# Reordering the last three half batches between attention and experts

## The diff under test

Half 5 starts 8 steps earlier, and its scatters come at rel 50 instead of 66, so that all 8 lie inside the last group. The sums of the first 12 heads of halves 6 and 7 make one trip through DRAM together. For the last group's heads, half 6 no longer makes that trip: VectorE takes the reciprocal of the sums straight from the output tile in step 12 of the last group, and SyncE copies its rows into place before the loads of x and of the rows. The first half of half 6's projection is put into the last step of the last group. Four of the ups go from ScalarE to VectorE, which makes both parts of them (`up_both`); others are made later. In the tail the orders of VectorE, ScalarE and GpSimd change, and the arithmetic that finds each tile's expert and row is shorter. The loads of wu 0 and 1 move from group 12 to group 13.

```diff
@@ -104,7 +104,7 @@
 
 def first_step(h):
 
-    return STEPS * (2 * h + 3) + 14
+    return STEPS * (2 * h + 3) + 14 - 8 * (h == INSIDE - 1)
 
 
 def halves_at(i, c, last=INSIDE):
...
@@ -124,7 +125,7 @@
...
-    return order
+    return order + ([("op", INSIDE, c - LAST_OP)] if i == GROUPS - 1 and c >= LAST_OP else [])
...
@@ -435,23 +439,45 @@
...
+            def load_rc(h, heads):
 
...
+                        [some, DH, BLK])).then_inc(rt["end_rc_in" if h == INSIDE + 1 else "rc_in"], 16)
+
+            def return_recips(h):
+
+                b, u = divmod(h, 2)
+                sp.wait_ge(rt["recip_ready"], h + 1)
+                sp.dma_start(dram["recips"][b, u].rearrange("h (a s) -> (h a) s", s=sums.shape[1]), sums[:]).then_inc(rt["recip_stored"], 16)
+                sp.wait_ge(rt["recip_stored"], 16 * (h + 1))
+                load_rc(h, H)
+
+            def last_recips():
+
+                heads, cols = H - HPG, H * BLK // P
+                parts = heads * BLK // cols
+                for u in range(2):
+                    sp.wait_ge(o_stored[u], FREE + 16 * OUTS * (GROUPS - 1))
+                    sp.dma_start(sums_end[0:parts, u], dram["sums"][B - 1, u, 0:heads].rearrange("h (a s) -> (h a) s", s=cols)).then_inc(rt["sums_in"], 16)
+                sp.wait_ge(rt["recip_ready"], INSIDE + 1)
+                for u in range(2):
+                    sp.dma_start(dram["recips"][B - 1, u, 0:heads].rearrange("h (a s) -> (h a) s", s=cols), sums_end[0:parts, u]).then_inc(
+                        rt["recip_stored"], 16)
+                sp.wait_ge(rt["recip_stored"], 16 * (INSIDE + 2))
+                sp.wait_ge(rt["chosen_ready"], INSIDE)
+                sp.wait_ge(rt["ms_ready"], 2 * INSIDE)
+                load_rc(INSIDE, heads)
+
+            def load_last_rows(h, recips):
+
+                sp.wait_ge(rt["last_recip_ready"], h - INSIDE + 1)
+                for head in range(HPG):
+                    at = (HPG + head) * DH
+                    sp.dma_start(rc(h)[at:at + DH, 1, :], recips[2 * DH * head + DH:2 * DH * (head + 1), :]).then_inc(
+                        last_rc_in[h - INSIDE], 16)
...
-                h = (i - 3) // 2 if i % 2 and i >= 3 else None
+                h = (i - 3) // 2 if i % 2 and 3 <= i < GROUPS - 1 else None
                 if i == GROUPS - 1:
-                    sp.wait_ge(o_stored[1], FREE + 16 * OUTS * i)
-                    load_sums(INSIDE + 1, INSIDE, 12)
-                    sp.wait_ge(rt["ms_ready"], 2 * INSIDE)
-                    return_recips(INSIDE + 1, INSIDE, 12)
+                    last_recips()
+                if h == INSIDE - 1:
+                    begin_half(h)
+                    return_recips(h)
                 store_out(g, b, 0)
                 if i % G == 1:
                     load_gate_row(i // G)
-                if h is not None:
+                if i == GROUPS - 1:
+                    load_last_rows(INSIDE, wo[:].rearrange("p c d -> p (c d)"))
+                    load_x(INSIDE)
+                    load_rc(INSIDE + 1, H - HPG)
+                    change_rows(INSIDE)
+                    load_x(INSIDE + 1)
+                if h is not None and h < INSIDE - 1:
                     begin_half(h)
                 if nxt:
                     store_maxima((g + 1) % G, i + 1)
                 if h is not None:
-                    return_recips(h, h + (h == INSIDE), H)
+                    if h < INSIDE - 1:
+                        return_recips(h)
                     change_rows(h)
                 if i == GROUPS - G + 1:
-                    for e in (2, 3, 7):
+                    for e in (0, 1, 2, 3, 7):
                         load_up(e)
-                if i == GROUPS - 1:
-                    load_x(INSIDE + 1)
-                    load_up(6)
                 store_out(g, b, 1)
                 if b < B - 1:
                     sp.wait_ge(pv_done[1], FREE + NU // 2 * (i + 1))
                     load_stacks(g, b + 1)
-                if i == GROUPS - G:
-                    sp.wait_ge(vs_ready, NG + GROUPS)
-                    for e in range(2):
-                        load_up(e)
...
-            sp.wait_ge(rt["last_recip_ready"], 1)
-            for head in range(HPG):
-                at = (HPG + head) * DH
-                sp.dma_start(rc(INSIDE + 1)[at:at + DH, 1, :], out_sb[0][2 * DH * head + DH:2 * DH * (head + 1), :]).then_inc(rt["rc_in"], 16)
+            load_last_rows(INSIDE + 1, out_sb[0])
+            load_up(6)
...
@@ -934,14 +957,9 @@
                         take_ratio(h)
                     if rel == 47:
                         copy_xn(h)
-                m = (STEPS * i + c - STEPS * (GROUPS - 2) - 14) // 2
-                if c % 2 == 0 and 0 <= m < 2 * KC:
+                m = (STEPS * i + c - STEPS * (GROUPS - 2) - 19) // 2
+                if c % 2 and 0 <= m < 2 * KC:
                     up_high(m)
-                m = (STEPS * i + c - STEPS * (GROUPS - 1) - 5) // 2
-                if c % 2 and 0 <= m < 2 * KC:
-                    if m == 0:
-                        act.wait_ge(pv_done[1], FREE + NU // 2 * (GROUPS - 1))
-                    up_high(2 * KC + m)
 
             deviation(0)
             steps(step)
...
-            for m in range(4 * KC, 6 * KC):
+            for m in range(4 * KC, 5 * KC):
                 up_high(m)
             for part in range(2):
                 take_z(a, part)
+            for part in range(2):
+                take_squares(a, part)
             for kc in range(KC):
                 take_transposed(a, kc)
-            for part in range(2):
-                take_squares(a, part)
             for part in range(2):
                 take_z(b, part)
             for part in range(2):
                 take_xn(a, part)
+            copy_xn(a)
             take_ratio(a)
-            copy_xn(a)
...
@@ -985,6 +1003,8 @@
                 take_xn(b, part)
             copy_xn(b)
             take_ratio(b)
+            for m in range(5 * KC, 6 * KC):
+                up_high(m)
             act.wait_ge(rt["base_ready"], 4 * B)
             for m in range(6 * KC, 8 * KC):
                 if m == 7 * KC:
...
                 for h, rel in halves_at(i, c):
-                    if 66 <= rel < 66 + 2 * NB:
-                        scatter(h, rel - 66)
+                    start = 50 if h == INSIDE - 1 else 66
+                    if start <= rel < start + 2 * NB:
+                        scatter(h, rel - start)
                 for h, rel in halves_at(i, c):
                     if rel == 22:
                         take_rstd(h)
                     if rel == 42:
                         take_rrms(h)
-                if i % G == G - 1 and c == 10:
+                if i % G == G - 1 and c == (7 if i == GROUPS - 1 else 10):
                     weigh_out(i // G)
 
             def take_v(g, b):
...
-            for m in range(5):
-                scatter(a - 1, m)
             take_rstd(a)
-            for m in range(5, 2 * NB):
-                scatter(a - 1, m)
-            pl.wait_ge(rt["rc_in"], 16 * (KC * 2 * B + HPG))
+            pl.wait_ge(last_rc_in[1], 16 * HPG)
             nc.gpsimd.iota(tile[:], pattern=[[1, TILES]], base=0, channel_multiplier=0,
                            allow_small_or_imprecise_dtypes=True).then_inc(rt["tile_ready"], 1)
+            take_rrms(a)
             take_rstd(b)
-            take_rrms(a)
...
+            def take_last_recips():
+
+                parts = (H - HPG) * BLK // sums.shape[1]
+                dve.wait_ge(rt["sums_in"], 16 * (INSIDE + 2))
+                nc.vector.reciprocal(sums_end[0:parts], sums_end[0:parts]).then_inc(rt["recip_ready"], 1)
+
+            def recips_of_group(qb, out):
+
+                dve.wait_ge(o_used, FREE + 2 * (GROUPS - 1) + qb + 1)
+                if qb:
+                    dve.wait_ge(o_stored[0], FREE + 16 * OUTS * GROUPS)
+                else:
+                    dve.wait_ge(rt["wog_ready"], B)
+                nc.vector.reciprocal(out, out_sb[qb][:]).then_inc(rt["last_recip_ready"], 1)
...
@@ -1259,14 +1290,12 @@
...
-                    if h == INSIDE:
-                        dve.wait_ge(o_stored[0], FREE + 16 * OUTS * GROUPS)
-                        dve.wait_ge(rt["rc_in"], 16 * KC * (h + 2))
-                    if h == INSIDE + 1:
-                        dve.wait_ge(o_stored[1], FREE + 16 * OUTS * (GROUPS - 2))
-                elif h == INSIDE + 1:
-                    dve.wait_ge(o_stored[1], FREE + 16 * (OUTS * GROUPS - 1))
-                    dve.wait_ge(rt["rc_in"], 16 * (KC * 2 * B + HPG))
+                    if h >= INSIDE:
+                        dve.wait_ge(o_stored[h - INSIDE], FREE + 16 * OUTS * (GROUPS - 2))
+                        dve.wait_ge(*((rt["rc_in"], 16 * KC * (h + 1)) if h == INSIDE else (rt["end_rc_in"], 16 * KC)))
+                elif h >= INSIDE:
+                    dve.wait_ge(o_stored[h - INSIDE], FREE + 16 * (OUTS * GROUPS - (h - INSIDE)))
```

(146 more changed lines are left out.)

## What the kernel has to compute

```python
h = layernorm(x) * (1 + ca) + sa
x = x + ga * mha(h, wq, wk, wv, wo)              # causal, 16 heads of 16
h = layernorm(x) * (1 + cb) + sb
xn = rms_norm(h, norm_scale)
top, idx = top_k(xn @ w_router.T, 2)             # 8 experts
w = softmax(top)
u, gate = split(xn_of_each_pair @ w_up[idx].T)   # 256 -> 2 x 512
down = (u * silu(gate)) @ w_down[idx].T          # 512 -> 256
x = x + gb * (h + sum(down * w))
```

## Where the time went without the edit

| quantity | value |
|---|---|
| time, median of 3 runs | 1128.64 us (1126.01 to 1129.27) |
| the profiled execution's own time | 1127.69 us |
| span in its profile | 1125.7 us |
| busy: TensorE / VectorE / ScalarE / GpSimd | 986.2 / 780.4 / 570.7 / 436.4 us |
| last exponential of attention starts | 683.32 us, two in 0.87 us |
| last product with the values (TensorE) | 684.81 to 685.67 us |
| last scatter of rows issued by GpSimd | 741.80 us, 1.56 us long |
| last piece of wul on VectorE | a run of four from 741.25 us, 4.87 us long |
| first load of the expert stage (exp_x) issued | 751.93 us |

### One profiled run, no edit

How to read it: one execution, slowest core, us unless ns; L and a number is a source line. 1 busy time by engine, 2 the same in 40 slices (tenths; PEclk the granted TensorE clock), 3 DMA queues, 4 the chain that set the end, 5 groups by cost and what they waited for, 6 DMA issues and landing times. The chain is left out here.

```text
span 1125.7 us, 20490 instructions
## 1 busy us (share of the span) xinstructions
PE 986.2 (88%) x5994; PEld 569.8 (51%) x5995; DVE 780.4 (69%) x2460; ACT 570.7 (51%) x938; POOL 436.4 (39%) x568
## 2 busy tenths in 40 slices
PE   4898999998999999999999877318999999999995
PEld 2454433333333333333332323317888888888884
DVE  3657688886898889988889854665555555555552
ACT  1454466664766667666576794434333333333331
POOL 1332232222225334253342445433555555555553
PEclk9999999998999999999999988558999999999998
DMA  4396295444257453664534407432444444444443
GB/s 152 123 231 159 95 156 89 68 65 110 38 112 142 61 131 73 112 142 64 136 65 151 178 27 250 198 111 52 80 80 79 83 80 82 80 81 80 81 78 51
DMA packets 85692, 118.96 MB, mean 106 GB/s; under 512 B 16017, under 2 KB 60566, under 8 KB 83958
## 3 DMA queue, kind: packets, MB, share of 16 engines
q1 hardware_dynamic: 68918, 91.03, 35.0%
q0 software_dynamic: 16704, 27.08, 13.6%
HBM read 77.02 MB, written 39.53 MB: 104 GB/s over the span
## 5 line engine op out<-in xcount | busy, mean ns | idle before, releaser
L808 ACT ACTIVATE att_prob<-att_ps 128x384 f32<-128x384 f32 (+2 forms) x384 | 303.0, 812 | 169.5 <-PE att_ps L729 166.9
L609 PE MATMUL att_ps<-att_ks,att_qs 96*128 96x512 bf16 (+3 forms) x768 | 247.3, 334 | 31.8 <-DVE att_negmax L1126 17.9
L1124 DVE CUSTOM_DVE_ANT_0 att_masked<-att_ps,mask 128x128 bf16<-128x128 f32 (+3 forms) x512 | 236.2, 482 | 17.2 <-PE att_ps L609 16.3
L729 PE MATMUL att_ps<-att_qs,att_ks 98*128 98x512 bf16 (+3 forms) x768 | 238.9, 333 | 10.0 <-ACT att_prob L808 8.2
L1002 POOL TENSOR_SCALAR_AFFINE_SELECT att_prob<-att_prob 128x256 f32<-128x256 f32 x256 | 109.2, 427 | 333.7 <-ACT att_prob L808 332.3
L609 PEld LDWEIGHTS att_ps<-att_ks,att_qs 96*128 96x128 bf16 x768 | 75.1, 98 | 248.2 <-issue 65.7
L1126 DVE TENSOR_REDUCE att_negmax<-att_ps 128x1 f32<-128x512 f32 x256 | 175.5, 686 | 28.6 <-PE att_ps L609 24.2
L706 PE MATMUL att_ps<-att_prob,att_vs 128*32 128x512 f32 (+3 forms) x1536 | 168.5, 512 | 1.4 <-POOL att_prob L1002 1.1
L1736 POOL DMA_INDIRECT exp_gb<-batch_gates,exp_batch x71 | 70.0, 986 | 164.2 <-DVE exp_y L1753 90.7
L1727 POOL DMA_INDIRECT out<-exp_y,exp_token x71 | 112.6, 1586 | 28.9 <-issue 21.4
L1770 DVE TENSOR_TENSOR exp_h<-exp_h,exp_ps 128x512 f32<-128x512 f32 x71 | 48.9, 688 | 104.9 <-PE exp_ps L1649 104.9
(11 more groups left out here) (193 smaller groups left out, 1505.0 us busy)
## 6 DMA issues: line engine op xcount, KB each, us to landing
att_qs<-q_parts SPq DMA_DIRECT2D x96, 128.0 KB, 4.6
att_ks<-k_parts SPq DMA_DIRECT2D x96, 128.0 KB, 7.2
exp_x<-x_by_expert SPq DMA_DIRECT2D x71, 129.0 KB, 2.1
wu<-in_wu SPq DMA_DIRECT2D x8, 1024.0 KB, 7.5
q_parts<-prj_parts SPq DMA_DIRECT2D x16, 384.0 KB, 2.5
k_parts<-prj_parts SPq DMA_DIRECT2D x16, 384.0 KB, 2.6
prj_x<-in_x SPq DMA_DIRECT2D x8, 512.0 KB, 5.3
rte_x<-in_x SPq DMA_DIRECT2D x8, 512.0 KB, 5.0
```

The source lines that it names most:

```text
L609: return nc.tensor.matmul(ps[:, bank, 0:n], qs[g][0:PRODUCTS * DH, head, qt * P:(qt + 1) * P], ks[g][0:PRODUCTS * DH, head, k0:k0 + n], st ...
L729: ins = nc.tensor.matmul(ps[:, bank, at:at + width], ks[g][0:ROWS, head, kt * P:(kt + 1) * P], qs[g][0:ROWS, head, q0:q0 + width], start=T ...
L808: nc.scalar.activation(prob[s % 2][:, head, 0:n], ps[:, ST + 2 * (c % 2):ST + 2 * (c % 2) + 2, :].rearrange("p a n -> p (a n)")[:, 0:n], A ...
L1124: return nc.vector.tensor_tensor_reduce(masked[v][:, 0:n], ps[:, bank, 0:n], keep["mask"][:, BLK - n:], -1.0, -MASKED, ALU.add, ALU.min, out)
```

## Forecast, written ahead of the run

Bound by ScalarE in the last group (18.03 of 20 us), then by the last two half batches' serial chain ending in 16 GpSimd scatters. Last group zero, scatters' end minus 7: 1121.5 us, range 1113 to 1128.

## Timing with the edit

About level: a run takes 0.29% less time than it did.

| | before | after |
|---|---|---|
| time, median | 1129.69 us (1126.01 to 1132.12, 20 runs) | 1125.96 us (1123.97 to 1128.63, 20 runs) |
| ratio to before | 1 | 0.9971, 95% interval 0.9963 to 0.9979 |
| span of the profiled execution | 1125.7 us | 1122.5 us |
| last product with the values ends | 685.67 us | 687.71 us |
| half 7's reciprocal starts (VectorE) | 688.51 us | 689.95 us |

The kernel became 3.73 us faster. In the profiled executions the expert stage starts 3.68 us earlier. But the end of attention is 2.04 us later; from there to the expert stage it takes 754.07 - 685.67 = 68.40 us before and 750.39 - 687.71 = 62.68 us after, 5.72 us less.

What follows compares the result with a forecast made beforehand.

Steps and rivals of the forecast that it cites:

- The end of the scatters 7 us earlier: Tail, GpSimd: scatters begin about 8 us earlier and the last ends about 7 us earlier than 743.36.
- Gain and loss in the last group counted as zero: Last group: ScalarE sheds 4.6 us at most, VectorE gets about 13 us more and TensorE may wait; net zero.
- Half 7's reciprocal next behind attention: Tail, VectorE: after attention, half 7's 3.35 us reciprocal is among what stays in front of half 6's mean.
- Half 6's mean at 695.5 us, 5 us earlier: Tail: half 6's mean, subtracted at 700.57 before, comes at about 695.5, with its division done before attention ends.
- The orders in the tail bring 2 to 3 us: Tail: half 7 loses ups and products ahead of its slots, half 6's columns come sooner; another 2 to 3 us.
- Rows and VectorE's own end follow: Tail: the shorter row arithmetic lets VectorE follow the scatters' earlier end; no separate size.

## Afterwards

### Why the direction was right and the size was twice too large

**Main cause of the measured 3.73 us.** Half 7, the last half batch, needs less time from the reciprocal of its sums of weights to its first scatter of rows: 38.92 us (689.95 to 728.87) instead of 44.07 us (688.51 to 732.58), 5.15 us less. The reciprocal itself came 1.44 us later, so the scatter came 3.71 us earlier. And the last scatters set the start of the expert stage: in seven of the eight traces (before, after and six variants of them) its first transposition starts 10.4 to 10.7 us after the last scatter has been issued (11.7 us in the eighth), while from VectorE's last piece of wul it is anything from 8.0 to 10.3 us.

Of the 5.15 us, 2.42 us lie between VectorE's search for half 7's best experts and the end of its columns (5.48 us instead of 7.90 us), where 1.29 us of other work stand ahead of the slots instead of 3.85 us. Another 0.63 us come because GpSimd is done with half 6 sooner, whose first scatter comes 4.06 us earlier (715.40 us instead of 719.46). The other 2.10 us lie ahead of the search; which part of the change brought them, and which the 4.06 us of half 6, was not separated. With 2.54 us of other work put back ahead of half 7's slots the changed kernel took 1128.72 us instead of 1125.96. With the new order ahead of those slots alone in the kernel before there was no gain (1132.61 against 1130.58 us): half 7's columns then waited for a ratio from ScalarE (7.62 us from search to columns), and its scatters followed those of half 6 without a gap. In the changed kernel and the four of its variants that keep this order, half 7's first scatter follows its reciprocal by 38.5 to 39.8 us, wherever the reciprocal stands between 685.75 and 692.37 us (with part of the old order put back, by 40.6 us).

**What was forecast.** The end of the scatters 7 us earlier, a last group of attention that neither gains nor loses, 1121.5 us. The time lay in the range and the direction was right, but the gain was half of the forecast.

- *Gain and loss in the last group counted as zero.* This step failed. The gain on ScalarE was sized well: 4.6 us at most, 4.08 us in the trace (the same exponentials at 675.52 us instead of 679.60). The loss was sized too low and looked for on the wrong engine. VectorE got 5.07 us more work in those 20 us, from 11.90 to 16.97, and not about 13; its division held TensorE for 1.15 us only in the kernel with half 5's scatters put back behind the group. What stopped TensorE, 3.72 us, was GpSimd: eight scatters, 12.1 us in a row, stood ahead of the cuts of the causal edge. And half 6's projection, 2.66 us and begun at the lower clock, stood ahead of the last product with the values. Attention ended 2.04 us later than before.
- *Half 7's reciprocal next behind attention.* This step failed too: the forecast saw no wait ahead of it. The first residual sum of half 6, which stands ahead of the reciprocal, waits for both loads of x, the second of which landed only at about 689.3 us. With attention late as well, the reciprocal of half 7 started at 689.95 us, 1.44 us later than before.
- *Half 6's mean at 695.5 us, 5 us earlier.* It came at 697.79 us, 2.78 us earlier; with both of these delays removed it came at 693.70 us. And these 5 us were counted on to the end of the scatters, though in the changed kernel half 7, not half 6, set it: half 7's search came 0.66 us earlier only.
- *The orders in the tail bring 2 to 3 us.* Borne out: half 7 got from its search to its columns 2.42 us faster, and 2.8 us were lost with part of the old order put back.
- *Rows and VectorE's own end follow.* Borne out: the tiles' rows were done at 734.1 us instead of 741.5 us, and VectorE's last piece of wul at 741.39 us instead of 746.12.

**Where the missing 3.4 us went** (about 7.1 forecast, 3.73 measured). The two delays lie side by side ahead of half 7's reciprocal, so that neither shows when it is removed alone. With half 5's scatters put back behind the last group the kernel took 1126.65 us, with half 6's sum waiting for its own x only 1125.28 us, and with both 1122.85 us, 3.1 us below the changed kernel. The reciprocal then started at 685.75 us and half 7's first scatter at 725.50 us, 3.37 us earlier than in the changed kernel. The projection in the last step was a loss as well: with that part alone put back behind the group, and so without the wait for x ahead of the reciprocal, the kernel took 1123.60 us. All three together were not tried.

### What to carry to other kernels

When work moves into the last steps of a stage, ask of every engine that shares it what stands behind the new work in its order: here idle time of GpSimd was filled with scatters, and the next cut came late. Of two chains that end in the same queue, bringing one forward (half 6) is worth only as much as the other (half 7) allows, so no work of the first should be put ahead of the input of the second. A counting wait for "all loads" where one is enough stays hidden until the work ahead of it gets fast; and two delays side by side have to be removed together, or each looks harmless.

### What the runs showed of the hardware

GpSimd's work takes longer beside some of VectorE's. The groups of GpSimd from 655 to 690 us, before and after (count, busy us, mean ns of one):

```profile
L1002 POOL TENSOR_SCALAR_AFFINE_SELECT att_prob<-att_prob 128x256 f32<-128x256 f32 x16 | 6.8, 428 | 21.6 <-ACT att_prob L808 21.5
```

```profile
L1022 POOL TENSOR_SCALAR_AFFINE_SELECT att_prob<-att_prob 128x256 f32<-128x256 f32 x16 | 10.3, 665 | 5.9 <-ACT att_prob L831 5.9
```

The same 16 cuts took 428 ns each before and 665 ns after. The three scatters that start from 667 to 672 us, beside VectorE's ups, took 1.56 to 1.68 us; two beside its reciprocal took 0.96 us. But not every scatter beside an up is stretched: in the run of six pieces from 734.00 to 741.39 us one scatter took 2.00 us and the last three 0.96 us each:

```profile
669.03 1.68 POOL L1072 DMA_INDIRECT x_by_expert<-rte_xn,rte_pos  x1 [0.30 <-issue]
...
674.27 0.96 POOL L1072 DMA_INDIRECT x_by_expert<-rte_xn,rte_pos  x1 [0.30 <-issue]
...
734.12 2.00 POOL L1072 DMA_INDIRECT x_by_expert<-rte_xn,rte_pos  x1 [0.30 <-issue]
736.42 0.96 POOL L1072 DMA_INDIRECT x_by_expert<-rte_xn,rte_pos  x1 [0.30 <-issue]
```

```profile
734.00 7.39 DVE L1437 SCALAR_TENSOR_TENSOR wul<-wu,rte_scol,wuh 128x1024 fp32r<-128x1024 f32 x6
```

The Trainium skill, SBUF — State Buffer, in its section "SBUF: two separate sides", says that VectorE and GpSimd share one pair of ports by an exclusive lock, which a VectorE operation can hold in a mode that uses both ports, or, against a GpSimd operation that reads SBUF, with two inputs in SBUF. The trace agrees in part: beside the ups, whose second piece has two such inputs, the cuts and some scatters are stretched, and beside the reciprocal with one input two scatters are not; the three scatters of 0.96 us beside ups it leaves open. What this cost the kernel was not measured by itself.
